# A graph network layer pair on one core: small VectorE operations of the edge pass rewritten on two tensors

## The edit

Two constant tiles are set once: `eps` (1e-5) and `zero`. In `spreads` the addition of epsilon, until now a tensor_scalar with an immediate, becomes a tensor_tensor addition. A new tensor_tensor subtraction writes `neg`, zero minus the mean. The two products that made `nmr` with scalar_tensor_tensor (times -1.0, times the second tensor) become tensor_tensor multiplications of `neg`. VectorE waits once for the constants, and before the `nmr` of the first normalisation it waits for `neg`. The tiles of these operations are all 128 x 7 in f32.

```diff
+            eps = lb("eps", [P, G], F32)
+            zero = lb("zero", [P, G], F32)
+            neg = [[lb(f"neg{k}{b}", [P, G], F32) for b in two] for k in two]
...
                     pool.memset(mh[:], -0.5).then_inc(half_set, 1)
-                    pool.wait_ge(half_set, 1)
+                    pool.memset(eps[:], EPS).then_inc(half_set, 1)
+                    pool.memset(zero[:], 0.0).then_inc(half_set, 1)
+                    pool.wait_ge(half_set, 3)
...
-                        dve.tensor_scalar_add(ve[k][g % 2][:], mv[k][g % 2][:, :, 1], EPS).then_inc(then, 1)
+                        dve.tensor_tensor(ve[k][g % 2][:], mv[k][g % 2][:, :, 1], eps[:], ALU.add).then_inc(then, 1)
+                        dve.tensor_tensor(neg[k][g % 2][:], zero[:], mv[k][g % 2][:, :, 0], ALU.subtract).then_inc(small, 1)
+                        n[0] += 1
...
                     n = [0]
+                    dve.wait_ge(half_set, 3)
...
-                            dve.scalar_tensor_tensor(nmr[1][b][:], mv[1][b][:, :, 0], -1.0, sc3[b][:], ALU.mult, ALU.mult).then_inc(nm2, 1)
+                            dve.tensor_tensor(nmr[1][b][:], neg[1][b][:], sc3[b][:], ALU.mult).then_inc(nm2, 1)
...
+                            dve.wait_ge(small, n[0])
                             dve.wait_ge(rstd1, g + 1)
-                            dve.scalar_tensor_tensor(nmr[0][g % 2][:], mv[0][g % 2][:, :, 0], -1.0, rstd[0][g % 2][:], ALU.mult, ALU.mult).then_inc(nm1, 1)
+                            dve.tensor_tensor(nmr[0][g % 2][:], neg[0][g % 2][:], rstd[0][g % 2][:], ALU.mult).then_inc(nm1, 1)
```

## The program it belongs to

```python
h = jnp.maximum(_layernorm(x, axis=-1), 0.0)        # (x - m) / sqrt(v + 1e-5)
# layer 0: per node type projections, softmax over the edges of a node, then
h = jax.nn.gelu(aggr, approximate=False)
trans = (einsum('no,top->tnp', h, Wa) + ba)[node_type, rng]
res = trans * a + node_inp * (1.0 - a)
normed = (res - mu) * jax.lax.rsqrt(var + 1e-05)
x = x + normed * ln_g[node_type] + ln_b[node_type]
h = jnp.maximum(_layernorm(x, axis=-1), 0.0)
x = x + graph_conv(graph_conv(h))                   # layer 1, two convolutions
```

## Where the time went without the edit

| | |
|---|---|
| time, median of 3 | 2786.82 us (2781.35 to 2788.2) |
| profiled execution, own time | 2786.7 us |
| its span | 2785.0 us |
| VectorE (DVE) busy, whole span | 2060.8 us (74%) |
| TensorE (PE) busy, whole span | 1839.9 us (66%) |
| GpSimd (POOL) busy, whole span | 1657.6 us (60%) |
| stretch 1640 to 1985 us, edge pass at full depth | DVE 319.35, PE 298.51, ACT 218.64, POOL 203.13 us busy |
| granted TensorE clock there | 0.92 of full speed |

### Profiler output for the unedited kernel

One profiled execution on the slowest core, in us unless ns is written; L12 is line 12 of the kernel. 1 busy time (PEld: TensorE's weight loads), 2 busy tenths in 40 slices (PEclk: granted clock), 3 DMA queues, 4 the chain that ended last, 5 costly groups with the idle time before them and its releaser, 6 DMA issues. The chain is left out here.

```text
span 2785.0 us, 48869 instructions
## 1 busy us (share of the span) xinstructions
PE 1839.9 (66%) x12706; PEld 1453.9 (52%) x12706; DVE 2060.8 (74%) x7060; ACT 1168.5 (42%) x3211; POOL 1657.6 (60%) x1737
## 2 busy tenths in 40 slices
PE   4640000999999999999997298888567753333332
PEld 1110000899999999999996165555345432222221
DVE  7995553999999999999996789989755543333333
ACT  0000000777777777777774156666422221111111
POOL 0002332877777777777774065556377767777776
PEclk9985555999999999999998599999755555555555
DMA  2005774677777777776774145555344442222222
GB/s 53 0 0 182 248 249 143 173 184 182 187 181 185 183 184 184 182 186 183 181 186 111 32 127 151 151 135 150 109 128 132 133 106 71 71 71 71 71 71 51
DMA packets 400270, 374.38 MB, mean 134 GB/s; under 512 B 60254, under 2 KB 342269, under 8 KB 397032
## 3 DMA queue, kind: packets, MB, share of 16 engines
q1 hardware_dynamic: 360856, 276.76, 36.3%
q0 software_dynamic: 31360, 64.76, 11.0%
q10 hardware_dynamic: 7806, 29.98, 2.6%
HBM read 227.43 MB, written 147.13 MB: 134 GB/s over the span
## 5 line engine op out<-in xcount | busy, mean ns | idle before, releaser
L1696 DVE TENSOR_TENSOR_SCAN conv_sT<-keep,conv_sT,conv_pT 128x128 f32<-128x128 bf16 x390 | 187.1, 480 | 383.3 <-PE conv_pT L1671 382.9
L1671 PE MATMUL conv_pT<-ident,conv_row 128*128 128x128 f32 x392 | 181.8, 464 | 405.9 <-ACT conv_row L1656 327.8
L814 POOL DMA_INDIRECT att_xsd<-xt,ends_i x392 | 390.6, 996 | 95.1 <-issue 94.3
L1671 PEld LDWEIGHTS conv_pT<-ident,conv_row 128*128 128x128 f32 x392 | 74.4, 190 | 497.3 <-ACT conv_row L1656 385.5
L995 PE MATMUL att_kvc<-att_hm,w_kv 128*128 128x128 f32 x2352 | 295.3, 275 | 0.0
L939 ACT ACTIVATE att_nhb<-att_nxr 128x128 f32<-128x128 f32 x391 | 168.8, 478 | 278.7 <-DMA att_nxr<-xt 278.7
L995 PEld LDWEIGHTS att_kvc<-att_hm,w_kv 128*128 128x128 f32 x2352 | 279.1, 192 | 0.0
L1677 PE MATMUL conv_pm<-w,conv_sT 128*128 128x128 f32 x784 | 257.9, 433 | 12.0 <-DVE conv_res L1703 11.4
L1656 ACT ACTIVATE conv_row<-conv_row,ats 128x128 f32<-128x128 f32 x196 | 78.6, 401 | 425.0 <-DMA conv_row<-t,idx 425.0
L1108 DVE TENSOR_TENSOR att_kvm<-att_kvc,att_rel_in 128x1024 f32<-128x1024 f32 x196 | 239.9, 1224 | 12.1 <-PE att_kvc L998 1.1
L1008 PE MATMUL att_kvc<-tab,att_noh 9*128 9x128 bf16 x391 | 53.4, 216 | 280.9 <-DMA att_noh<-node_hot 277.8
(11 more groups left out here) (240 smaller groups left out, 4837.3 us busy)
## 6 DMA issues: line engine op xcount, KB each, us to landing
att_mask_in_t<-type_row SPq DMA_DIRECT2D x196, 192.0 KB, 4.4
xt<-xr ACTq DMA_DIRECT2D x23, 1224.0 KB
att_nxr<-xt SPq DMA_DIRECT2D x97, 262.0 KB
att_rel_in<-rel_row SPq DMA_DIRECT2D x196, 128.0 KB
out_dram<-att_not SPq DMA_DIRECT2D x97, 256.0 KB
ta<-att_nhs SPq DMA_DIRECT2D x97, 256.0 KB
xr<-in_x_dram SPq DMA_DIRECT2D x22, 1088.0 KB
xd_rows<-att_xsd SPq DMA_DIRECT2D x196, 65.5 KB, 3.2
```

The source lines that it names most:

```text
L814: pool.indirect_dma_start(out=xsd[:, v, k, :], out_offset=None, in_=xt, in_offset=bass.IndirectOffsetOnAxis(ap=ends_i[:, n, k:k + 1], axis ...
L1671: nc.tensor.transpose(pT[:, n % 2, 0:P], row[:, n % R], ident[:]).then_inc(t_ready, 1)
L1696: dve.tensor_tensor_scan(sT[:, n % R], keep[:, n * P:(n + 1) * P], pT[:, n % 2, 0:P], before, ALU.mult, ALU.add).then_inc(s_ready, 1)
```

## Forecast, written ahead of the run

The prediction took VectorE's ordered list, in a loop with TensorE, to bound the edge pass. Net 1.59 us per step, 44 us over 28 steps, of which three quarters (33 us) reach the end, gave 2754 us, between 2741 and 2769.

## Timing with the edit

Run time stayed within half a per cent, up by 0.25%.

| | before | after |
|---|---|---|
| time, median | 2786.74 us (2781.35 to 2788.31, 15 runs) | 2793.1 us (2790.26 to 2795.16, 15 runs) |
| ratio, 95% interval | | 1.0025 [1.0017, 1.0033] |
| span of the profiled execution | 2785.0 us | 2791.1 us |
| DVE, PE busy in 1640 to 1985 us | 319.35, 298.51 us | 317.62, 297.41 us |
| granted TensorE clock there | 0.92 | 0.91 |

The kernel became 6 us slower where 33 us less were forecast. These are the groups of instructions of the kernel after, 1640 to 1985 us (count, busy us, mean ns, idle before); the first, second, fourth and fifth answer to the earlier trace rows.

A forecast was written before the change was run, and what follows sets the result against it.

The forecast's parts named there:

- The pace of the pass: Edge pass, 1640 to 1985 us: VectorE's ordered list sets the pace, in a loop with TensorE; VectorE busy 319 of 345 us.
- The reading of the held operations: Product at L1567 (1522 ns, twin 167) and addition at L1520 (384 ns) seem held until GpSimd's instruction is over.
- the 33 us that I expected: Whole kernel: three quarters of the net VectorE saving reaches the end, 1.2 us per step, or 33 us.
- The step that failed: VectorE's small operations in the edge pass: a tensor_tensor takes 145 ns and is not held behind GpSimd.
- the saving of 1.59 us per step: VectorE, edge pass: 1.38 at L1567, 0.48 at L1520, 0.02 at L1555, less 0.29 us for two negations; 44 us over 28 steps.
- The way to the other side: Edge pass: tensor_tensor forms held just as long, negations add 8 us plus some holds, 2797 us; slower by over 0.3%: 0.04.

## Review

### Why the prediction was wrong

**The pace of the pass.** I took VectorE's ordered list, in a loop with TensorE, for the limit. That is true behind the second addition, where each further negation lengthened a step by 0.08 us, and not at the place where the saving was to come from. From the addition of epsilon for the first normalisation, GpSimd runs its power (1.48 us) and the masking (3.10 us) without a break, and VectorE's product (minus mean times reciprocal deviation, which I had counted on to shrink by 1.38 us) is let go when the masking ends. It ended 4.82 us after the addition in the kernel before and in the one after, and later only where TensorE's projection was late. Nothing that VectorE saves or spends between these two points shows.

**The reading of the held operations was right.** The product of 128 x 7 took 1.5 us because it was held until the end of GpSimd's masking instruction. With the masking cut into one instruction per tile the product took 0.78 us on average, the step fell from 13.86 to 13.00 us, and the kernel took 2758.94 us, 0.9906 [0.9890, 0.9921] of before. So shortening the holds was worth 28 us. That this is close to the 33 us that I expected is in part luck: 0.86 us in each of 24 steps are 21 us. The rest came with the late steps, in which TensorE projected at a lower granted clock and which no longer occurred; my sum didn't have them. And short holds remain.

**The step that failed: "A tensor_tensor of this size took 145 ns, and I expect that it is not held."** This was the assumption on which the saving of 1.59 us per step stood. The new product took 1509 ns against 1522, and the addition 405 against 384. The 145 ns row came from an operation that runs when GpSimd isn't masking, so it said nothing on holds. It was the wrong comparison, since the scalar_tensor_tensor twin, which runs there as well, took only 167 ns too. What counts is where the two tensors lie. With the negated mean in PSUM the same tensor_tensor took 0.14 us during the masking. With both in SBUF it is held, whether there is a scalar beside them or not. The Trainium skill, in "SBUF — State Buffer" under "Who interferes with whom", says that a VectorE instruction with two SBUF inputs contends with a GpSimd instruction that reads SBUF, as does one with a single input in a mode that uses both ports, and that whoever issues first holds the shared pair for its whole instruction. The trace agrees for two inputs: the product took up to 2.17 us and ended within 0.03 us of the masking. The addition with an immediate has one input and took up to 1.09 us, until the masking ended, which would be the second kind, but no row shows its mode.

**A second failure stood behind it.** Even a product that isn't held gains next to nothing here, for the residual behind it has two tensors in SBUF as well. In the run with the PSUM operand the hold moved to it, from 544 to 1921 ns, a step lost only the 0.08 us that a negation had added, and the time was 2786.6 us. I subtracted the hold from one row without asking what the next operation of the list would meet.

**The way to the other side was the right one, and its size was luck.** The prediction had named it: the new forms are held just as long, and the negations come on top. I had priced it at 8 us, for two negations of 145 ns in each of 28 steps. The measured change is 6.4 us (2793.1 - 2786.74). The negations are the main cause: with them alone added, and all old forms kept, the kernel took 2791.8 us, 1.0017 [1.0008, 1.0026] of before, and with the new addition alone 2784.1 us, 0.9991 [0.9982, 1.0000]. But a negation takes only 0.08 us from start to start, and the first of each step is swallowed by the hold. The second lengthens a step by 0.07 to 0.08 us, 2 us in all. That 8 us lies near 6.4 us is luck. With four more beside each, an undisturbed step grew by 0.33 us, again those of the second place alone.

**The rest, about 4 us, goes with TensorE's clock.** In the profiled executions the pass itself, from the first to the last addition of epsilon in front of a product, grew by 4.2 us (388.7 against 384.5). Of this 2 us are the negations, and the remainder is what one late step has over a plain one (2.3 us). Plain is a step of 13.9 us in which only the product was held, late one in which TensorE projected at a lower clock and the masking waited for it. There were four steps of 16.3 us, each with TensorE's granted clock at 0.57 to 0.59 in the 8 us around its start, where before had three. The other executions say the same. The mean granted clock of the whole kernel was 0.777 in the median of 17 executions of the kernel after and of 11 with the negations alone (five late steps in its profile), against 0.779 in 27 of the kernel before, 0.780 in 11 with the new addition alone and 0.779 in 10 with the operand in PSUM (three late steps in each of their profiles). Between before and after this is about 14 us more at the lower level, an estimate from the mean clocks of 0.7793 and 0.7772 and spans of 2785 and 2791 us. A late step had some 6.7 such us and took 2.3 us longer than a plain one, a step with the second addition held had 3.4 and took 0.8 us longer. So 14 us at the lower level are worth about 3 to 5 us, also an estimate, and with the 2 us of the negations that covers the 6.4 us.

**What stays open** is why 0.08 us per step brought more time at the lower level. It isn't simply that a longer list does: with four more negations beside each, a plain step was 0.33 us longer still, and the profile had only two late steps, though 14 with the second addition held.

### What to carry to other kernels

A tiny VectorE operation with a mean far above its fastest (here 1522 ns against 167) may be held by something, and its end is to be compared with the ends of GpSimd's instructions. Changing its opcode didn't help here while two of its tensors were in SBUF, and moving one of them to PSUM only handed the hold to the next such operation. Shorter GpSimd instructions at that place did help: seven in place of two took 1% off the whole kernel. Before a saving is added up, find the chain that the operation's end really hangs on. Ahead of this hold, small additions were free, and savings would have been worthless. And a change of 0.08 us per step can cost three times its own sum, if TensorE's granted clock moves with it.

### What the runs showed of the hardware

Holds went the other way too. With the masking cut up, GpSimd's second power of a step took 1777 ns on average in place of 1478, for now it met VectorE's residual: in one step it ran from 1681.85 us on for 1.92 us, and the residual from 1681.51 to 1682.43 us. The split itself cost GpSimd 14% more busy time per step (214.78 us in 22 steps in place of 197.05 us in 23), and it had the room.

Small VectorE operations in a row overlap. A negation is shown with 157 ns, but the next operation starts 0.07 to 0.08 us after it, so its row overstates its price by half.

Operations with one tensor in PSUM, and the statistics with their single SBUF input, weren't held by the masking. In the kernel after the scan at L1509 took 1.02 us for 384 elements at 1811.86 us, with the masking running from 1811.76 us on, against 1.28 us for 512 elements at 1720.37 us without it. All 196 statistics on `edge_x`, with and without the masking beside them, took between 274 and 295 ns.

Three granted clocks around the start of a step, 1.00, 0.79 and 0.57 to 0.59 over 8 us, gave steps of 13.9, 14.7 and 16.2 us in the kernels before and after.
